# Third stage of a four-block kernel: the weights' sign on ScalarE, one rounding instruction on VectorE, shift and row parts placed first

## The diff under test

ScalarE takes sign(w + threshold) of each chunk into the mark buffer, at the end of its iterations 1 to 12. VectorE no longer computes the mark; its one instruction takes min(w > threshold, mark). The product of the reciprocal with the validity becomes an instruction with scalar operands. VectorE's shift of tile k+3 moves ahead of the statistics, and ScalarE's high part of the rows moves ahead of the context conversion.

```diff
+            def w1_sign(n):
+                u = n % 2
+                act.wait_ge(w1_in[u], (n - u) * 8 + 16)
+                act.wait_ge(prep, 4)
+                wait(act, w1_done, n - 1)
+                nc.scalar.activation(b_mark[u], w1raw[u], ACT.Sign, bias=thr[:, n // 4:n // 4 + 1]).then_inc(w1_mark, 1)
...
# ScalarE, c_body
                     if on(k + 3):
                         x_normal(k + 3)
+                    if on(k + 3):
+                        x_high(k + 3)
                     for e, i in conversions(k):
                         context_high_parts(e, i)
-                    if on(k + 3):
-                        x_high(k + 3)
+                    if 1 <= k < 13:
+                        w1_sign(k - 1)
...
# VectorE
             def round_weights(n, u, i):
-                dve.wait_ge(w1_in[u], (n - u) * 8 + 16)
+                dve.wait_ge(w1_mark, n + 1)
                 wait(dve, w1_done, n - 1)
-                V.tensor_scalar(b_mark[u], w1raw[u], nthr[:, bass.ds(i, 1)], None, ALU.is_lt).then_inc(w1_mark, 1)
-                dve.wait_ge(w1_mark, n + 1)
-                V.scalar_tensor_tensor(W1[:, bass.ds(n, 1), :].rearrange("p a w -> p (a w)"), w1raw[u], thr[:, bass.ds(i, 1)],
-                                       b_mark[u], ALU.is_gt, ALU.subtract).then_inc(w1_done, 1)
+                V.scalar_tensor_tensor(W1[:, n, :], w1raw[u], thr[:, i:i + 1],
+                                       b_mark[u], ALU.is_gt, ALU.min).then_inc(w1_done, 1)
...
# VectorE, c_body
+                if on(k + 3):
+                    c_shift_of(k + 3)
                 if k < 2:
                     first_context_low_parts(2 + k)
...
-                    V.tensor_tensor(c_sm[:, w, 4:5], c_sm[:, w, 3:4], valid[:, bass.ds(e, 1)], ALU.mult).then_inc(c_norm, 1)
-                if on(k + 3):
-                    c_shift_of(k + 3)
+                    V.tensor_scalar(c_sm[:, w, 4:5], c_sm[:, w, 3:4], 1.0, valid[:, e:e + 1], ALU.mult, ALU.mult).then_inc(c_norm, 1)
```

## The computation

```
x = x + xattn0(layernorm(x), ctx)          # stage 1
x = x + ffn0(layernorm(x), ...)            # stage 2, ternary weights
x = x + xattn1(layernorm(x), ctx, mask)    # stage 3: softmax(q ctx^T / sqrt(512)) ctx, zero where a batch has no valid row
x = x + ffn1(layernorm(x), wg, wu, wd)     # stage 4

# stage 4 rounds each weight matrix to three values
scale = clip(mean(abs(w)), 1e-5)
wq = clip(round(w / scale), -1, 1) * scale
```

## Baseline

| what | value |
|---|---|
| time, median of 3 runs | 732.08 us (731.34 to 732.31) |
| the profiled execution | 732.64 us, span 730.8 us |
| TensorE, VectorE, ScalarE, GpSimd busy | 90%, 85%, 61%, 54% of the span |
| VectorE busy from 373 to 435 us | 60.69 of 62 us |
| TensorE busy from 373 to 435 us | 53.76 of 62 us |
| ScalarE busy from 373 to 435 us | 24.98 of 62 us |
| DMA share from 373 to 435 us | 0.83 |
| chunk of 1,024 KB, issue to landing, median | 5.4 to 5.9 us |
| ScalarE function-table loads in the program | 4, of 1.3 us each |

### One profiled run, no edit

How to read it: one execution, slowest core, us unless ns; L and a number is a source line. 1 busy time by engine, 2 the same in 40 slices (tenths; PEclk the granted TensorE clock), 3 DMA queues, 4 the chain that set the end, 5 groups by cost and what they waited for, 6 DMA issues and landing times.

```text
span 730.8 us, 12502 instructions
## 1 busy us (share of the span) xinstructions
PE 657.5 (90%) x4067; PEld 375.6 (51%) x4098; DVE 617.9 (85%) x1370; ACT 445.8 (61%) x937; POOL 392.1 (54%) x291
## 2 busy tenths in 40 slices
PE   1688899999999999998999959897999999999996
PEld 0365566666757676833434424453554454544543
DVE  6889899999998886385999993588999998999875
ACT  3747567766777654474444431566877778777744
POOL 2023122323131322257888861049999999999980
PEclk9999999999999999998999989999999999999999
DMA  8971233423231414549898751243566665565621
GB/s 215 257 237 22 80 99 76 109 81 109 66 109 22 122 53 113 196 134 213 193 290 223 194 109 30 57 87 73 96 111 126 120 125 101 113 135 111 116 59 44
DMA packets 173130, 88.21 MB, mean 121 GB/s; under 512 B 150546, under 2 KB 152594, under 8 KB 172052
## 3 DMA queue, kind: packets, MB, share of 16 engines
q1 hardware_dynamic: 170164, 82.43, 46.9%
q0 software_dynamic: 2480, 4.33, 3.3%
q10 hardware_dynamic: 432, 0.79, 0.3%
HBM read 51.20 MB, written 4.19 MB: 76 GB/s over the span
## 4 chain that ended last, share of the span: by engine, by line
PE 35%; DVE 30%; issue 13%; ACT 10%; POOL 6%; DMA 4%; SPq 1%; POOLq 0%; DVEq 0%; ACTq 0%
PE ps L1796 9%; PE ps L1650 7%; PE ps L1665 5%; DVE arena L1179 3%; DMA arena<-arena 3%; PE ps L1776 3%; DVE X L1082 2%; PE ps L1868 2%; POOL arena L537 2%; POOL arena L538 2%; DVE arena L1172 2%; ACT arena L849 2%; DVE y_sm L1479 2%; PE ps L1722 2%; PE ps L1836 2%
## 5 line engine op out<-in xcount | busy, mean ns | idle before, releaser
L1650 PE MATMUL ps<-arena 128*128 128x256 f16 x1408 | 161.3, 274 | 10.6 <-DVE arena L1172 5.4
L1650 PEld LDWEIGHTS ps<-arena 128*128 128x128 f16 x1408 | 136.4, 98 | 36.3 <-DVE arena L1172 8.8
L465 POOL TENSOR_TENSOR arena<-arena 128x256 f16<-128x256 f32 x88 | 57.6, 673 | 180.8 <-ACT arena L636 180.4
L537 POOL TENSOR_TENSOR arena<-arena 128x1024 f32<-128x1024 f32 x44 | 103.7, 2356 | 42.9 <-DVE arena L1453 39.2
L1796 PE MATMUL ps<-arena 128*128 128x512 bf16 x486 | 115.5, 380 | 10.4 <-ACT arena L820 7.8
L538 POOL TENSOR_TENSOR arena<-arena 128x1024 f32<-128x1024 f32 x44 | 104.1, 2365 | 0.0
L1796 PEld LDWEIGHTS ps<-arena 128*128 128x128 bf16 x512 | 47.6, 98 | 68.4 <-DVE arena L1445 10.2
L1665 PE MATMUL ps<-arena 128*128 128x512 f16 x352 | 78.6, 380 | 3.5 <-POOL arena L465 3.5
L629 ACT ACTIVATE arena<-ps,gs 128x256 f32<-128x256 f32 x88 | 40.6, 465 | 52.8 <-PE ps L1650 52.7
L1868 PE MATMUL ps<-arena 128*128 128x512 bf16 x251 | 59.1, 379 | 2.0 <-ACT arena L893 1.8
L1740 PE MATMUL ps<-arena 128*128 128x512 f16 x256 | 59.2, 386 | 1.2 <-DMA arena<-arena 1.0
(11 more groups left out here) (158 smaller groups left out, 1240.1 us busy)
## 6 DMA issues: line engine op xcount, KB each, us to landing
arena<-in_ctx_t SPq DMA_DIRECT2D x7, 1024.0 KB, 6.1
arena<-in_wg_t SPq DMA_DIRECT2D x16, 256.0 KB, 3.9
arena<-in_wu_t SPq DMA_DIRECT2D x16, 256.0 KB, 4.2
arena<-in_wd_t SPq DMA_DIRECT2D x16, 256.0 KB, 5.0
arena<-in_ctx_n SPq DMA_DIRECT2D x4, 1024.0 KB, 9.6
arena<-in_wg_t SPq DMA_DIRECT2D x4, 1024.0 KB, 5.4
arena<-in_wu_t SPq DMA_DIRECT2D x4, 1024.0 KB, 5.9
arena<-in_wd_t SPq DMA_DIRECT2D x4, 1024.0 KB, 5.8
```

Of the source, the lines that this page charges most:

```text
L465: nc.gpsimd.tensor_tensor(hl[:, c, at:at + 2 * P], b_h[n % 4], hh[:, c, at:at + 2 * P], ALU.subtract).then_inc(b_hl_r, 1)
L537: nc.gpsimd.tensor_tensor(b[:, :, 0, :], a[:, :, 0, :], a[:, :, 1, :], ALU.add).then_inc(d_bfp, 1)
L1650: last = M(bank(n % 2)[:, 2 * P * i:2 * P * i + 2 * P], W[:, b, c * P:c * P + P], part[:, b, at:at + 2 * P], start=(b == 0 and part is xhT ...
```

## On the chip

Run time stayed within half a per cent, down by 0.38%.

| | before | after |
|---|---|---|
| time, median of 20 runs each, in turn | 732.34 us (729.99 to 735.7) | 729.88 us (727.24 to 732.47) |
| after : before | | 0.9962 (95% interval 0.9951 to 0.9974) |
| span of the profiled execution | 730.8 us | 727.8 us |
| VectorE busy from 373 to 435 us | 60.69 us | 40.79 us |
| ScalarE busy from 373 to 435 us | 24.98 us | 37.73 us |

The time fell by 2.5 us, a quarter of what was forecast. VectorE did get free: 20 us less work in a stretch of 62. But TensorE's wait, which VectorE's work had caused, is only 3.2 us shorter.

A forecast was written before the change was run, and what follows sets the result against it. VectorE's 8.20 us per tile against TensorE's 7.33 was taken as the bound; the 7.96 us wait plus about 1.5 and 0.5 us gives about 10 us at most, less 1 us for ScalarE's delay: 722.5 us, between 719.8 and 728.5.

The forecast's parts named there:

- TensorE's wait: Ahead of stage 4's first transposition: 7.96 us idle, released by VectorE, would go once VectorE follows TensorE closely.
- What limits the stage: Third stage: VectorE is full at 8.20 us per chunk against TensorE's 7.33, lagging 0.87 us per tile.
- The step that failed: the price of the sign's wait: ScalarE's queue, third stage: sign waits a microsecond or two for its chunk, delaying the next exponential; 1 us taken off.
- The slow instructions behind the wait: TensorE, start of stage 4: with no idle time ahead, readout and transposition give back about 1.5 and 0.5 us.
- The product's saving: VectorE, third stage: most of the product's 1.04 us goes; with the 2.13 us mark gone, some 5.2 us per tile remain.
- The way to slower: ScalarE: unshared function table, two 1.3 us loads per tile, about 8.5 us per tile, near 736 us; chance of slower 0.07.

## Review

### Why the prediction was wrong

The forecast was 722.5 us; measured were 729.88. The forecast's own terms, about 10 us off the 732.08 us of before and 1 us back on, add up to 723.1 us; nothing in it says where the other 0.6 us come from.

**What limits the stage: right.** TensorE runs ahead, VectorE's lag appears as one idle time ahead of the first transposition of stage 4, and taking the work off VectorE would be worth that wait and the slow instructions behind it, about 10 us. With the same change and the chunk's load issued first in SyncE's iteration, the wait was zero, the readout behind it 3.62 us, and the kernel took 721.99 us, 10.5 us less than the kernel before beside it (732.52).

**The step that failed: the price of the sign's wait.** The prediction saw that the sign of a weight chunk stands in ScalarE's queue an iteration earlier than the rounding had, just when its chunk's load has been issued. It gave this "a microsecond or two", mostly swallowed by TensorE's lead, and took off 1 us. In the trace the sign waited 27.1 us in nine waits, up to 6.1 us, and the 7.4 us that were missing come from these waits: leaving the later loads out gave 721.72 us, issuing them earlier 721.99 us, and moving the sign behind the exponential of the next iteration, where its chunk has mostly landed, 723.62 us. This is the main cause of the small gain.

Two things made 1 us too little. First, the waits feed themselves: the next exponential stands behind the sign, its probabilities are split and transposed, those transposes stand in SyncE's queue ahead of the load of the chunk two further on, and that chunk's sign waits for the load. In the last round of this loop the signs of chunks 9 and 11 (counted from 0) start 16.08 us apart (409.68 to 425.76), 8.04 us per tile where TensorE needs 7.33. (About 1 us of that round is a row transpose that took 2.27 us for 1.21; no run shows why.)

What counts is not the sum of the waits but whether a setback can be made up. All three kernels that have the sign and the later loads show one: from the sign of chunk 4 to that of chunk 5 it takes 11.75 us in the change (367.24 to 378.99), 11.92 with the load issued first, 10.86 with the sign moved behind the exponential. There two context loads of 1,024 KB each stand ahead in SyncE's queue, and the transposes of the probabilities behind them took 2.82 and 3.02 us in the change; that the loads slow them is read from their order and was not tested. From chunk 5 to chunk 11 the signs then start 7.80 us apart in the change (378.99 to 425.76), slower than TensorE, so ScalarE's lag grows as VectorE's had; with the sign moved it is 7.20 us, and 1.52 us of TensorE's wait remain; with the load first it is 6.80 us, and none remains, though the sign still waits 15.6 us there.

Secondly, TensorE's lead can't swallow the last wait: the tile that releases the transposition stands on VectorE behind the last rounding. The load of that last chunk, issued at 420.01 us, takes 5.72 us, the sign 2.01, rounding and normalising end at 431.45, and TensorE starts at 431.50 after 4.78 us idle.

**The slow instructions behind the wait: not given back, since the wait stayed.** After 4.78 us idle TensorE's granted clock was 0.68 on average from 432 to 440 us, a mean of its two levels of 1.2 and 2.4 GHz, and the readout took 5.94 us for 3.62. With the load issued first there was no idle time, and the same stretch had 1.00. Why the readout took longer than the 5.10 us of before, behind a shorter wait, no run shows.

**The product's saving: there in the change, smaller by itself.** The prediction took most of the 1.04 us of the product (reciprocal times validity) off VectorE. In the change that came: the product took 0.21 us and the rounding behind it 2.35 as before (medians). But with the product in scalar form and the order of the change, and the rounding left on VectorE, the period per tile fell by 0.32 us only (8.20 to 7.88): the rounding behind it took 3.12 us for 2.35, the mark 1.67 for 2.13. That kernel took 729.24 us, as the whole change did.

**The way to slower didn't happen.** Sign and exponential share a function table: the program has four table loads of 1.3 us, before and after, and the sign took 2.00 us, as estimated.

### What to carry to other kernels

An instruction that moves to a freer engine takes its waits along, and there they hold up all that stands behind it in that engine's queue; before moving it, compare when its input lands with when its new place in the queue comes up, not only the two busy times. Then follow the delayed instruction round to the load that it waits for: if that load is issued behind work that the delay holds up, the wait can feed itself from one iteration to the next. Here moving the load up in SyncE's program, ahead of two transposes, or the sign behind the next exponential in ScalarE's, was worth 6 to 8 us; the change without either was worth 2.5.

### What the runs showed of the hardware

VectorE and GpSimd hold each other up. In the kernel before, the one-column product with two inputs in on-chip memory took 1.04 us while GpSimd's 2.12 us subtraction ran, and 0.16 us in iterations where none ran beside it; in scalar form it takes 0.21 us. GpSimd's low part of the probabilities, of 1.15 us (median before), took 2.0 us in the change (median), where in most iterations it starts while VectorE rounds. The Trainium skill, "SBUF — State Buffer", section "Who interferes with whom", says that a VectorE instruction with two SBUF inputs contends with a GpSimd instruction that reads SBUF. The trace agrees, with 1.04 against 0.16 us; and the run with the scalar product but without the sign shows that taking one such instruction out doesn't end the wait: of 0.83 us saved there, 0.32 us were left in the period.

The Trainium skill, "Perfetto Trace Analysis", section "Optimizing Scalar/DVE Operations", says that with VectorE saturated, offloading to ScalarE may make sense. Here 2.00 us of sign replaced 2.13 us of mark, and whether it paid was decided by the load's place in the queue: 729.88 us or 721.99 us.
